# Scale search with turned tiles: differences by VectorE and GpSimd, block sums by TensorE

## The chip, the cores and the metric

The kernel runs on the eight cores of one Trainium2 chip, two cores to each of four sequences; every core computes 256 of a sequence's 512 rows and repeats the work that both need. The metric is the device time of the slowest core, in microseconds (us). A core has five engines with queues of their own: TensorE (PE, with its weight loads as PEld), VectorE (DVE), ScalarE (ACT), GpSimd (POOL) and SyncE (SP, which issues transfers). They run in order and meet by semaphores.

## The reference, cut to what matters

The program is eight residual blocks on x of 4x512x512: graph attention, a broadcast feed-forward block, latent attention, a feed-forward block with quantised weights, grouped attention, a mixture of experts, a learned graph, and a GELU feed-forward block. The change touches the quantisation of the fourth block's two weights (2048x512 and 512x2048):

```
SHRINKS = np.linspace(0.4, 1.0, 16)
wb = w.reshape(O, I // 64, 64)
amax = jnp.max(jnp.abs(wb), axis=-1, keepdims=True)
base = jnp.maximum(amax, 1e-08) / 15
for s in SHRINKS:
    scale = base * s
    deq = jnp.clip(jnp.round(wb / scale), -15, 15) * scale
    err = jnp.sum((deq - wb) ** 2, axis=-1, keepdims=True)
    upd = err < best_err
    best_err = jnp.where(upd, err, best_err)
    best_scale = jnp.where(upd, scale, best_scale)
deq = jnp.clip(jnp.round(wb / best_scale), -15, 15) * best_scale
```

For each block of 64 weights, sixteen scales are tried and the one with the least squared error is kept. This needs no activations, so it can be done at any time before the fourth block.

## The kernel before, in words

`ScaleSearch` spreads the search over the earlier stages. The weights are 16 tiles of 128 partitions by 1024 columns; each tile holds 16 blocks a partition and is tried with 16 scales, so there are 256 steps. Work is cut into slots: slot i of an engine does that engine's part of step i less a fixed lag. Each stage writes its own instructions and calls `search.slots(...)` between them with a number of slots, so the order on each engine is written out by hand. The graph stage has 56 slots (eight first, then two a head and two at the borders, one after each half of a round), the broadcast feed-forward stage 100 (32 while its weights are split into halves, four to each of eight pieces, then 16 in each of its four steps, and 4), the preparation of the latent attention's weights 59, and the latent attention the rest, four to a head. Every stage ends with a barrier of all engines.

A step before: GpSimd makes an 8-bit level from the scaled absolute weights (L288, `ss_below`), at most six ahead. TensorE forms the difference of level times scale and weight in PSUM, in two halves of 512 columns; each has two matmuls of 64 output rows on the weights, which are kept as a high and a low float16 half stacked on the partitions (L311, `ss_stack`), and two on the levels read as 8-bit floats (L314). ScalarE squares each half from PSUM to SBUF (L358). VectorE sums the squares over blocks of 64 (L394, `ss_errors`). Lags are 1, 2 and 4 slots. Four PSUM banks serve as a ring, two in the latent stage.

Once per tile: ScalarE takes the absolute value (L321), VectorE finds the block maxima and scales the tile (`build_unit`, L368 to L372), ScalarE takes the high half (L325) and issues two pairs of transfers that stack the halves, VectorE takes the low half (L378), and later chooses the best scale (`choose`, L443 to L448).

Other names in what follows. In the graph stage a head's scores are masked by VectorE (L907), turned into exponentials by ScalarE (L829), turned by TensorE (L757, 16 transposes) and copied from PSUM by VectorE (L925) and ScalarE (L845), before L769 multiplies them. In the feed-forward stage VectorE takes the low half of each weight piece (L1206, 128x2048, eight times) and L1232 is one of its instructions on a single row. In the latent stage L1678 normalises scores. After the search, in the fourth block, L1976 (VectorE) turns levels into weights. In a late stage L2115 and L2121 (GpSimd) subtract two tiles, and L2297 (TensorE) multiplies with 32 output rows, in groups of columns of the array, as the broadcast block's `WAYS` do.

## Time and profile before

| | us |
|---|---|
| median of the 2 runs shown | 1308.58 |
| the two runs | 1281.28 and 1335.89 |
| the profiled execution | 1280.42 |
| its span on the slowest core (6) | 1278.6 |
| spans of the eight cores | 1263.8 to 1278.6 |
| VectorE busy | 917.7 (72%) |
| TensorE matmuls busy | 909.7 (71%) |
| ScalarE busy | 665.7 (52%) |
| GpSimd busy | 402.0 (31%) |

Busy times are of core 6. A group of instructions is named by its line in the kernel, its engine, the operation, and output<-input tiles with their sizes (partitions x columns). In rows by stretch, the numbers are the stretch, its length, each engine's busy time with the number of instructions, then TensorE's granted clock (1 is the upper level), the busy share of the transfer engines and GB/s. In the rows of waits, the engine and tile that waited are followed by whom they waited for: us in total, times, the longest. Rows of single lines show ns at least, in the median and at most. In the timeline a row has its start, its length, the engine, the line, and the idle time ahead of it in brackets.

### The profile page before, as it was taken

How to read it: one execution, taken by the hardware profiler on the slowest of the kernel's cores; microseconds unless marked ns; L12 is line 12 of the kernel's file. 1: busy time of each engine (PE TensorE's matmuls, PEld its weight loads, DVE VectorE, ACT ScalarE, POOL GpSimd, SP SyncE). 2: the span in 40 equal slices, each digit the busy share in tenths (PEclk: the TensorE clock that was granted, in tenths of full speed). 3: DMA queues.
4: the chain of work that ended last, by engine and by line, in shares of the span. 5: the costliest groups of instructions: out<-in, count | busy, mean ns of one | idle time of the engine just before them, and what ended most of it. 6: DMA issues, size and time to landing. Idle time of an engine off the chain costs nothing. (4 is left out here: it accounts for less than half of the span.)

```text
span 1278.6 us, 15680 instructions; the slowest of 8 cores (1263.8 to 1278.6 us)
## 1 busy us (share of the span) xinstructions
PE 909.7 (71%) x5216; PEld 447.6 (35%) x5224; DVE 917.7 (72%) x1512; ACT 665.7 (52%) x1252; POOL 402.0 (31%) x377
## 2 busy tenths in 40 slices
PE   2677679886445577775798567788766686867947
PEld 1233234332222122222442223444435552325624
DVE  5557782777689489989988768978958786754750
ACT  2667543664466166664587455543655423853522
POOL 3522110220536055552655333300000005952900
PEclk9778778677568788887899889999877786987979
DMA  7200100001642111112841100001220002423500
GB/s 213 59 1 0 25 9 1 26 9 26 199 141 80 33 34 34 34 34 104 282 134 34 58 1 18 1 1 66 99 98 21 1 1 87 145 75 111 157 9 17
DMA packets 27105, 79.14 MB, mean 62 GB/s; under 512 B 4593, under 2 KB 6258, under 8 KB 23058
## 3 DMA queue, kind: packets, MB, share of 16 engines
q1 hardware_dynamic: 20610, 67.38, 16.6%
q10 hardware_dynamic: 6416, 10.76, 3.2%
q8 instruction: 43, 0.70, 0.2%
q14 instruction: 36, 0.29, 0.1%
HBM read 69.20 MB, written 0.52 MB: 55 GB/s over the span
## 5 line engine op out<-in xcount | busy, mean ns | idle before, releaser
L288 POOL TENSOR_SCALAR ss_below<-ss_unit 128x1024 uint8<-128x1024 f32 x256 | 286.7, 1120 | 491.0 <-PE psum L314 416.5
L311 PE MATMUL psum<-ss_stack,ss_minus 128*64 128x512 f16 x1024 | 244.6, 435 | 144.3 <-ACT ss_error L358 115.2
L394 DVE TENSOR_REDUCE ss_errors<-ss_error 128x16 f32<-128x1024 f32 x256 | 298.8, 1211 | 40.8 <-ACT ss_error L358 36.4
L358 ACT ACTIVATE ss_error<-psum 128x512 f32<-128x512 f32 x512 | 272.6, 610 | 72.3 <-PE psum L314 42.6
L314 PE MATMUL psum<-ss_below,ss_add 128*64 128x512 fp8e4 x1024 | 242.5, 429 | 0.0
L311 PEld LDWEIGHTS psum<-ss_stack,ss_minus 128*64 128x64 f16 x1024 | 71.2, 117 | 306.3 <-issue 242.2
L314 PEld LDWEIGHTS psum<-ss_below,ss_add 128*64 128x64 bf16 x1024 | 75.0, 120 | 30.3 <-issue 17.0
L2218 POOL CAST gq_ident<-ident 128x128 f16<-128x128 f32 x1 | 0.3, 291 | 232.1 <-POOLq L64 232.1
L769 PE MATMUL psum<-gat_probs_t,gat_feat 128*64 128x512 f32 (+1 forms) x128 | 56.5, 597 | 12.4 <-ACT gat_sum_t L853 12.4
L925 DVE COPY gat_probs_t<-psum 128x512 f32<-128x512 f32 (+1 forms) x32 | 17.7, 552 | 53.0 <-PE psum L757 53.0
L1769 DVE MAX8 th_top<-th_work 128x8 f32<-128x512 f32 x80 | 54.8, 685 | 0.1
L1771 DVE MATCH_REPLACE8 th_work<-th_top,th_work 128x512 f32<-128x512 f32 x80 | 54.0, 676 | 0.0
L2418 DVE TENSOR_REDUCE gq_nmx<-psum 128x1 f32<-128x512 f32 x64 | 41.4, 685 | 12.4 <-PE psum L2271 12.4
L757 PE MATMUL psum<-ident,gat_scores 128*128 128x128 f32 x192 | 33.7, 322 | 22.4 <-DVE gat_probs_t L925 16.2
L2121 POOL TENSOR_TENSOR w_low<-s_whole,w_high 128x512 bf16<-128x512 f32 x32 | 37.4, 1200 | 34.9 <-ACT w_high L2107 34.9
L2356 ACT ACTIVATE gq_probs_t<-psum 128x512 f32<-128x512 f32 x64 | 36.2, 604 | 6.8 <-PE psum L2282 6.8
L845 ACT ACTIVATE gat_probs_t<-psum 128x512 f32<-128x512 f32 (+1 forms) x32 | 15.7, 491 | 45.8 <-PE psum L757 45.7
L1594 PE MATMUL psum<-out_weights,lat_lat_t 128*128 128x512 f32 x64 | 33.7, 676 | 7.1 <-DVE x_own L1704 4.7
L820 ACT ACTIVATE gat_scores<-psum,gat_self 128x512 f32<-128x512 f32 x48 | 29.5, 687 | 17.1 <-PE psum L736 17.1
L757 PEld LDWEIGHTS psum<-ident,gat_scores 128*128 128x128 f32 x192 | 24.6, 161 | 35.5 <-DVE gat_probs_t L925 20.5
L769 PEld LDWEIGHTS psum<-gat_probs_t,gat_feat 128*64 128x64 f32 x128 | 21.1, 170 | 43.1 <-issue 37.8
L829 ACT ACTIVATE gat_scores<-gat_scores,gat_nmx 128x512 f32<-128x512 f32 x48 | 34.3, 742 | 3.4 <-DVE gat_nmx L912 3.4
(441 smaller groups left out, 1870.8 us busy)
## 6 DMA issues: line engine op xcount, KB each, us to landing
ss_w<-in_w_quantised SPq DMA_DIRECT2D x16, 512.0 KB, 3.8
ss_stack<-ss_halves ACTq DMA_DIRECT2D x64, 128.0 KB, 2.6
bf_whole<-in_d_w SPq DMA_DIRECT2D x4, 1024.0 KB, 5.8
le_store<-in_d_w SPq DMA_DIRECT2D x4, 1024.0 KB
lw_wq<-in_Wq SPq DMA_DIRECT2D x4, 1024.0 KB, 8.0
out_weights<-in_Wo SPq DMA_DIRECT2D x4, 1024.0 KB, 6.8
ss_w<-in_w_quantised SPq DMA_DIRECT2D x4, 1024.0 KB, 4.9
ss_unit<-in_w_quantised SPq DMA_DIRECT2D x4, 1024.0 KB, 5.6
```

The costliest lines, as they stand in the source:

```text
L288: self.nc.gpsimd.tensor_scalar(self.below[:, n % self.RING, :], self.unit[:, g % self.UNITS, :], -1.0 / (FIRST + s), QMAX, ALU.mult, ALU.a ...
L311: nc.tensor.matmul(acc[half(row), :], self.minus[:], self.stack[:, g % self.UNITS, row, at], start=True, stop=False)
L314: last = nc.tensor.matmul(acc[half(row), :], self.add[:, s, half(row)], self.below[:, n % self.RING, at].bitcast(F8), start=False, stop=True)
L358: self.nc.scalar.activation(self.error[:, n % self.ERRORS, k * 512:(k + 1) * 512], self.psum[:, self.bank_of[2 * n + k], :], ACT.Square, b ...
L394: nc.vector.tensor_reduce(self.errors[:, g % 2, :, s], self.blocks(self.error[:, n % self.ERRORS, :]), AX.X, ALU.add).then_inc(self.summed, 1)
L757: last = nc.tensor.transpose(psum[:, TURNED[m % 2], t * P:(t + 1) * P], scores[:, h % RING, t, m * P:(m + 1) * P], ident[:])
L769: last = nc.tensor.matmul(psum[half, PV, 0:nt * P], feat[:, m, h * FO:(h + 1) * FO], probs_t[:, h % 2, m, 0:nt * P], start=(m == 0), stop= ...
L1769: self.nc.vector.max(self.top[:, t, :], self.work[:, t, :]).then_inc(self.taken, 1)
L1771: self.nc.vector.match_replace(self.work[:, t, :], self.top[:, t, :], self.work[:, t, :], LOWEST).then_inc(self.taken, 1)
L2121: self.nc.gpsimd.tensor_tensor(low, place, high, ALU.subtract).then_inc(self.low_ready, 1)
L2356: nc.scalar.activation(probs_t[:, p % PROBS, 1 - n % 2, n // 2 * 2:n // 2 * 2 + 2, :].rearrange("p m n -> p (m n)"), psum[:, TRANSPOSED + ...
L2418: nc.vector.tensor_reduce(nmx[:, p % 2, t, half:half + 1], psum[:, NATURAL + u % RING, :], AX.X, ALU.max, negate=True).then_inc(maxed, 1)
```

## The change

The whole search is done on turned tiles. VectorE scales the absolute weights in place (`ss_w`), TensorE transposes the tile in eight 128x128 pieces, and ScalarE copies them to `ss_unit` in two halves, so that the 64 weights of a block now lie on partitions. A step is then:

- GpSimd makes the level (L300 in the new kernel), as before up to six ahead, now limited by the differences that still read a buffer.
- The difference level times scale less weight goes to SBUF in float: by VectorE in one SCALAR_TENSOR_TENSOR (L324) for 14 of 16 scales, by GpSimd in two instructions (L313, L316) for scales 5 and 13.
- ScalarE squares 1024 columns in place (L415).
- TensorE sums over the partitions of a block: four float32 matmuls of 32 output rows by 256 columns (L377), with a matrix of ones and zeros that puts scale s on its own rows, accumulated in one PSUM bank over the 16 scales. The lags are 1, 2 and 5 slots.

Once per tile ScalarE copies the sums (128x256), TensorE turns them with two transposes, and VectorE chooses from PSUM. The float16 halves, their stack and its 64 transfers are gone. Two PSUM banks, 6 and 7, are used in all stages. The error buffers are seven instead of five. The load of a tile moves from slot 6 to slot 12 on SP's queue. The numbers of slots in the stages are as they were.

```diff
@@ constants
-    ADD, SQUARE, SUM = 1, 2, 4
+    DIFFER, SQUARE, SUM = 1, 2, 5
     RING = 6
-    ERRORS = 5
+    ERRORS = 7
+    ROWS = 32
+    BANK_PAIR = (6, 7)
+    BY_POOL = (5, 13)
@@ sp_slot
-        if at == 6 and g + 3 < self.GROUPS:
+        if at == 12 and g + 3 < self.GROUPS:
             self.load(sp, g + 3)
@@ GpSimd
-            wait(pool, self.unit_ready, g + 1)
-            wait(pool, self.differed, 2 * (n - self.RING + 1))
-            self.nc.gpsimd.tensor_scalar(self.below[:, n % self.RING, :], self.unit[:, g % self.UNITS, :],
-                                         -1.0 / (FIRST + s), QMAX, ALU.mult, ALU.add).then_inc(self.rounds, 1)
+            wait(pool, self.unit_ready, 2 * (g + 1))
+            self.wait_differences(pool, i - self.RING)
+            self.nc.gpsimd.tensor_scalar(self.level[:, i % self.RING, :], self.unit[:, g % self.UNITS, :],
+                                         1.0 / (FIRST + s), QMAX, ALU.mult, ALU.min).then_inc(self.rounds, 1)
+        n = i - self.DIFFER
+        if 0 <= n < self.STEPS and self.of_pool(n):
+            self.differ_pool(pool, n)
+    def differ_pool(self, pool, n):
...
+        pool.wait_ge(self.rounds, n + 1)
+        wait(pool, self.summed, n - self.ERRORS + 1)
+        nc.gpsimd.tensor_scalar(error, self.level[:, n % self.RING, :], float(FIRST + s), None,
+                                ALU.mult).then_inc(self.multiplied, 1)
+        pool.wait_ge(self.multiplied, self.differences(n, True))
+        nc.gpsimd.tensor_tensor(error, error, self.unit[:, g % self.UNITS, :],
+                                ALU.subtract).then_inc(self.differed[1], 1)
@@ VectorE
+    def differ(self, dve, n):
...
+        dve.wait_ge(self.rounds, n + 1)
+        wait(dve, self.summed, n - self.ERRORS + 1)
+        self.nc.vector.scalar_tensor_tensor(self.error[:, n % self.ERRORS, :], self.level[:, n % self.RING, :],
+                                            float(FIRST + s), self.unit[:, g % self.UNITS, :],
+                                            ALU.mult, ALU.subtract).then_inc(self.differed[0], 1)
-            dve.wait_ge(self.squared, 2 * n + 2)
-            nc.vector.tensor_reduce(self.errors[:, g % 2, :, s],
-                                    self.blocks(self.error[:, n % self.ERRORS, :]),
-                                    AX.X, ALU.add).then_inc(self.summed, 1)
@@ TensorE
-            for row in range(2):
-                nc.tensor.matmul(acc[half(row), :], self.minus[:], self.stack[:, g % self.UNITS, row, at],
-                                 start=True, stop=False)
-            for row in range(2):
-                last = nc.tensor.matmul(acc[half(row), :], self.add[:, s, half(row)],
-                                        self.below[:, n % self.RING, at].bitcast(F8), start=False, stop=True)
+        pe.wait_ge(self.squared, n + 1)
+        columns = self.error[:, n % self.ERRORS, :].rearrange("p (k q n) -> p q k n", k=2, q=4)
+        for q in range(4):
+            last = self.nc.tensor.matmul(
+                self.sum_place(g, slice(q * self.ROWS, (q + 1) * self.ROWS)),
+                self.pick[:, s, :], columns[:, q], start=(s == 0), stop=(s == SHRINKS - 1))
@@ TensorE, once per tile: turn_unit in slots 7 and 10, turn_sums in slot 13
+            last = nc.tensor.transpose(self.psum[:, bank, q * P:(q + 1) * P], self.wt[:, g % 2, at:at + P],
+                                       self.ident[:])
@@ ScalarE
-            self.nc.scalar.activation(self.error[:, n % self.ERRORS, k * 512:(k + 1) * 512],
-                                      self.psum[:, self.bank_of[2 * n + k], :],
-                                      ACT.Square, bias=QMAX * (FIRST + n % SHRINKS)).then_inc(self.squared, 1)
+        self.wait_difference(act, n)
+        error = self.error[:, n % self.ERRORS, :]
+        self.nc.scalar.activation(error, error, ACT.Square).then_inc(self.squared, 1)
```

On VectorE, in the preparation of the latent attention's weights (one tile of 16 scales), before and with the change:

```order
L394 TENSOR_REDUCE ss_errors<-ss_error 128x16 x8
L368 TENSOR_REDUCE ss_base<-ss_w 128x16
L369 TENSOR_SCALAR ss_base<-ss_base 128x16
L370 TENSOR_SCALAR ss_runit<-ss_base 128x16
L371 RECIPROCAL ss_runit<-ss_runit 128x16
L372 TENSOR_TENSOR ss_unit<-ss_w,ss_runit 128x1024
L394 TENSOR_REDUCE ss_errors<-ss_error 128x16 x3
L378 TENSOR_TENSOR ss_halves<-ss_unit,ss_halves 128x1024
L394 TENSOR_REDUCE ss_errors<-ss_error 128x16 x5
```

```order
L324 SCALAR_TENSOR_TENSOR ss_error<-ss_level,ss_unit 128x1024 x5
L423 TENSOR_REDUCE ss_base<-ss_w 128x16
L424 TENSOR_SCALAR ss_base<-ss_base 128x16
L425 TENSOR_SCALAR ss_runit<-ss_base 128x16
L426 RECIPROCAL ss_runit<-ss_runit 128x16
L427 TENSOR_TENSOR ss_w<-ss_w,ss_runit 128x1024
L324 SCALAR_TENSOR_TENSOR ss_error<-ss_level,ss_unit 128x1024 x9
```

Sixteen reductions have become fourteen two-input instructions, and the low half is gone.

On GpSimd in the same stage stood one row, 59 levels. Now the start of the stage reads:

```order
L300 TENSOR_SCALAR ss_level<-ss_unit 128x1024 x3
L313 TENSOR_SCALAR ss_error<-ss_level 128x1024
L316 TENSOR_TENSOR ss_error<-ss_error,ss_unit 128x1024
L300 TENSOR_SCALAR ss_level<-ss_unit 128x1024 x8
L313 TENSOR_SCALAR ss_error<-ss_level 128x1024
L316 TENSOR_TENSOR ss_error<-ss_error,ss_unit 128x1024
L300 TENSOR_SCALAR ss_level<-ss_unit 128x1024 x8
```

A difference in two passes stands behind every eighth level.

On TensorE, one head of the graph stage's first layer, before and with the change:

```order
L757 MATMUL psum<-ident,gat_scores 128x128 x16
L736 MATMUL psum<-gat_nb_rows,gat_select 128x512
L311 MATMUL psum<-ss_stack,ss_minus 64x512 x2
L314 MATMUL psum<-ss_below,ss_add 64x512 x2
L311 MATMUL psum<-ss_stack,ss_minus 64x512 x2
L314 MATMUL psum<-ss_below,ss_add 64x512 x2
L769 MATMUL psum<-gat_probs_t,gat_feat 64x512 x4
```

```order
L798 MATMUL psum<-ident,gat_scores 128x128 x16
L777 MATMUL psum<-gat_nb_rows,gat_select 128x512
L377 MATMUL psum<-ss_error,ss_pick 32x256 x4
L810 MATMUL psum<-gat_probs_t,gat_feat 64x512 x4
L377 MATMUL psum<-ss_error,ss_pick 32x256 x4
```

A slot's eight matmuls before the heads' own have become four of half the columns and half the rows.

## Rows read from the trace of the kernel before

**Rows 1.** The page's head: span, and each engine's busy time and share.
```profile
span 1278.6 us, 15680 instructions; the slowest of 8 cores (1263.8 to 1278.6 us)
PE 909.7 (71%) x5216; PEld 447.6 (35%) x5224; DVE 917.7 (72%) x1512; ACT 665.7 (52%) x1252; POOL 402.0 (31%) x377
```

**Rows 2.** Busy time by stretch, core 6; columns as explained above.
```profile
35.00:322.00 287.00, 220.82 (x944) 99.66 (x944) 191.97 (x374) 157.30 (x325) 62.84 (x56) 0.77 0.06 16
331.00:412.00 81.00, 42.40 (x256) 18.30 (x256) 68.83 (x61) 50.95 (x76) 45.23 (x38) 0.71 0.51 163
429.00:580.00 151.00, 111.95 (x832) 38.46 (x832) 125.98 (x185) 87.96 (x165) 67.08 (x63) 0.83 0.13 36
598.00:715.00 117.00, 100.76 (x664) 46.49 (x664) 98.50 (x102) 86.14 (x159) 65.39 (x59) 0.95 0.46 149
722.00:866.00 144.00, 106.31 (x566) 50.04 (x566) 115.36 (x168) 73.15 (x151) 45.00 (x41) 0.92 0.06 17
```

**Rows 3.** Waits over the whole span: us in total, times, longest.
```profile
POOL ss_below L288 <- PE psum L314: 416.5, 156, 32.2
PE psum L311 <- ACT ss_error L358: 115.2, 82, 6.1
DVE gat_probs_t L925 <- PE psum L757: 53.0, 25, 14.4
```

**Rows 4.** Timeline in the graph stage, 115 to 120 us, ScalarE and TensorE.
```profile
115.65 0.23 ACT L829 ACTIVATION_READ_ACCUMULATOR gat_scores<-gat_scores,gat_nmx 128x1 f32 x1
117.44 0.40 PE L311 MATMUL psum<-ss_stack,ss_minus 128*64 128x512 f16 x1
119.68 1.09 PE L757 MATMUL psum<-ident,gat_scores 128*128 128x128 f32 x8
```

**Rows 5.** Groups by line: busy us, mean ns, idle before.
```profile
L394 DVE TENSOR_REDUCE ss_errors<-ss_error 128x16 f32<-128x1024 f32 x256 | 298.8, 1211 | 40.8 <-ACT ss_error L358 36.4 <-PEq L64 4.1
L378 DVE TENSOR_TENSOR ss_halves<-ss_unit,ss_halves 128x1024 f16<-128x1024 f32 x16 | 22.1, 1378 | 1.1 <-ACT ss_halves L325 1.1
```

**Rows 6.** Single lines of VectorE and GpSimd: least, median, most ns.
```profile
L1976 DVE SCALAR_TENSOR_TENSOR qw_w<-ss_error,qw_negative x8: 2277/2278/2293, 963.7 to 991.1; 128x2048 f32<-128x2048 int8 x8
L445 DVE SCALAR_TENSOR_TENSOR ss_errors<-ss_errors,ss_shrink x16: 424/1140/1159, 171.5 to 879.2; 128x256 f32<-128x256 f32 x16
L288 POOL TENSOR_SCALAR ss_below<-ss_unit x256: 1047/1047/3218, 34.9 to 829.7; 128x1024 uint8<-128x1024 f32 x128
```

**Rows 7.** Timeline of TensorE: two search pairs, and eight matmuls of 32 rows.
```profile
605.09 0.41 PE L314 MATMUL psum<-ss_below,ss_add 128*64 128x512 fp8e4 x2
605.30 0.41 PE L311 MATMUL psum<-ss_stack,ss_minus 128*64 128x512 f16 x2
...
1091.04 0.64 PE L2297 MATMUL psum<-gq_probs_t,gq_v_one 128*32 128x256 f32 x8
```

**Rows 8.** Subtractions of two tiles on GpSimd: least, median, most ns.
```profile
L2115 POOL TENSOR_TENSOR down_low<-s_whole,down_high x12: 1154/1159/1997, 1114.3 to 1140.7; 128x512 bf16<-128x512 f32 x12
L2115 POOL TENSOR_TENSOR gate_low<-s_whole,gate_high x4: 3090/3096/3106, 1077.3 to 1091.2; 128x1536 bf16<-128x1536 f32 x4
```

**Rows 9.** Timeline of VectorE and GpSimd where they meet, at 46 and 412 us.
```profile
45.89 5.28 POOL L288 TENSOR_SCALAR ss_below<-ss_unit 128x1024 uint8<-128x1024 f32 x4
47.08 2.05 DVE L378 TENSOR_TENSOR ss_halves<-ss_unit,ss_halves 128x1024 f16<-128x1024 f32 x1
...
412.18 1.22 DVE L378 TENSOR_TENSOR ss_halves<-ss_unit,ss_halves 128x1024 f16<-128x1024 f32 x1
412.68 1.62 POOL L288 TENSOR_SCALAR ss_below<-ss_unit 128x1024 uint8<-128x1024 f32 x1 [5.99 <-PE psum L314]
```

**Rows 10.** Timeline of GpSimd: the same levels in two successive feed-forward steps.
```profile
452.60 5.68 POOL L288 TENSOR_SCALAR ss_below<-ss_unit 128x1024 uint8<-128x1024 f32 x5 [1.01 <-PE psum L314]
486.57 5.68 POOL L288 TENSOR_SCALAR ss_below<-ss_unit 128x1024 uint8<-128x1024 f32 x5 [1.01 <-PE psum L314]
```

**Rows 11.** A line of VectorE in the feed-forward steps: least, median, most ns.
```profile
L1232 DVE TENSOR_TENSOR le_store<-le_store,bf_rows x5: 680/680/681, 427.7 to 539.9; 1x512 f32<-1x512 f32 x5
```

205 lines of the change are left out of this document (108 added, 97 removed).

## The prediction, as it was put on record before the run

> **What bounds the kernel now.** I read the page's first part, then the busy time by stretch, the waits, single lines with their extremes, and pieces of the timeline. The profiled execution took 1280.42 us (span 1278.6 on core 6); no engine is busy for more than 72% of it [rows 1], so the stages have to be read one by one. The search runs in five stretches [rows 2]: the graph stage (35 to 322, 56 slots), the feed-forward stage while its weights are split (331 to 412, 32 slots) and during its four steps (429 to 580, 64 slots), the weights of the latent stage (598 to 715, 59 slots), and the latent stage itself (722 to about 866, the last 41). VectorE is busy 67%, 85%, 83%, 84% and 80% of them, in this order. TensorE is at 77% in the first and 86% in the fourth. In the waits, GpSimd idles for 416.5 us behind TensorE's differences, TensorE waits 115.2 us for ScalarE's squares to empty a bank, and VectorE 53.0 us for turned probabilities [rows 3]. So VectorE is the fullest engine, and in the graph stage the search's matmuls stand between ScalarE's exponentials and the turn that they release: exponentials end at 115.9, TensorE is at search matmuls from 117.4, and turns only at 119.7 [rows 4].
>
> **What goes and what comes, per slot of one scale.** VectorE loses a reduction of 1.21 us [rows 5], which reads one tile, and gains in 14 of 16 slots a SCALAR_TENSOR_TENSOR of two SBUF tiles. The nearest row is 2.28 us for 2048 columns with 8-bit and float inputs [rows 6]; against 0.42 us for 256 in the shortest L445, the slope is 1.04 ns a column and 1024 columns take 1.22 us. ScalarE loses two squares of 512 columns from PSUM for one of 1024 from SBUF. TensorE loses eight half-width matmuls, which start in pairs 0.21 us apart at the upper level (2.4 GHz) of the clock [rows 7], 0.86 us a slot and twice that at 1.2 GHz. It gains four float matmuls of 32 columns by 256: eight such took 0.64 us [rows 7], so 0.32 us, if their groups overlap as there. Its own work in other stages stays. GpSimd keeps its level, 1.05 us, and in slots 5 and 13 adds a multiplication (a level's 1.05) and a subtraction of two tiles: 1.16 us for 512 columns and 3.10 for 1536 [rows 8] give 2.13 for 1024.
>
> Per tile of 16 scales VectorE also drops the low half (1.38 us in the mean [rows 5]); ScalarE drops the high half and four DMA issues of the stack and copies 2x512 and 256 columns instead. TensorE gains ten transposes, about 1.3 us. I cost these at nothing on the path except VectorE's, since ScalarE is idle for 26% or more of each stretch [rows 2]. SP's next load moves from slot 6 to slot 12, still a slot group before it is read: nothing. GpSimd now waits for a free error buffer before its difference; behind it stand the next levels, but six of them are buffered: nothing. The opening stage is set by its similarities and loses two conversions beside them: nothing.
>
> **The term that decides: two-input instructions of VectorE against GpSimd.** L445, also a SCALAR_TENSOR_TENSOR of two SBUF tiles, takes 424 ns at best and 1140 in the median; a level takes 1047 in the median and up to 3218 [rows 6]. The timeline shows why. L378 starts at 47.08 within the second of four levels that began at 45.89; levels that are not held start 1.12 us apart (five take 5.68, a short wait included [rows 10]), so the second ends at 48.06, and L378 at 49.13, 1.07 us later. The four together last 5.28 us, where 3x1.12+1.05 = 4.41 would do: the third is done 0.90 after L378. The other way round, a level issued at 412.68 during L378 (412.18 to 413.40) ends at 414.30, 0.90 after it [rows 9]. They take turns: 1.07 us for a 1024-column instruction of VectorE, 0.90 for a level, 1.97 for the two. The reduction never paid this: its mean is 1.211 while GpSimd was running [rows 5]. The change makes 14 of 16 slots pay.
>
> Per tile the turn-taking work is 14x1.07 + 1.07 (scaling the tile) + 0.4 (choosing) = 16.5 on VectorE, 16x0.90 + 2x(0.90+1.98) = 20.2 on GpSimd, in all 36.7 us or 2.29 a slot. Here the Trainium skill's page "SBUF — State Buffer" (section "Who interferes with whom") speaks against the change: an instruction of VectorE with two SBUF inputs and one of GpSimd that reads SBUF exclude each other for the whole instruction. By its wording I would add whole durations, 14x1.22+1.6+16x1.05+2x3.18 = 41.6 us a tile or 2.60 a slot; the sum goes by the timeline's 2.29.
>
> **Stage by stage.**
> - Weights of the latent stage: VectorE does nothing but the search there, so the pair is wanted without a break: 59x2.29 = 135 us against 117 now, +18. Ends: -24 (VectorE alone, below) and +37 (2.60).
> - Splitting of the weights: 32x2.29 = 73 plus the eight subtractions L1206 of 2048 columns, 2.13 each (L1976's 2.28 for as many columns, less the 0.15 by which 1.07 is under 1.22) = 90, less the six levels GpSimd makes before VectorE starts (5.4): 85 us from 337.7, where 74 are spent now: +11. Ends -5 and +22.
> - The four steps: a step lasts 34.0 us now [rows 10]. Its 16 slots want 36.7 on the pair, and the stage's own instructions of 1x512, five at 0.68 as L1232 [rows 11], 3.4: 40.1, so +6 a step, +24. Ends -10 (VectorE's saving) and +50.
> - Latent stage: not saturated. GpSimd takes 41x0.90+5x2.88 = 51 us of 144. VectorE saves 10 us (44 reductions and two low halves against 38 differences) and I let half of the 38 differences, and six others, wait a level's 0.84 us: +21. Of the net 11, VectorE's idle 20% leaves about +6. Ends -8 and +25.
> - Graph stage: of VectorE's 53.0 us behind the turns the longest, 14.4, stands behind the layer's feature matmuls and stays [rows 3]. I take half of the remaining 39 as gone, since the search's matmuls shrink and now sum a scale that was squared three slots before: -20. Two slots a round on VectorE: savings of 9, waits of 12 for GpSimd, half on the chain: +2. Net -18; ends -40 and +10.
>
> Sum: -18+11+24+18+6 = +41, on 1280.4: **1321 us**. The two runs shown are 1281.28 and 1335.89; their median 1308.58 is the middle between them, and the profiled execution is like the faster one. Against that, 2% (about what can be told from no change) are 1255 and 1306.
>
> **Rivals.**
> 1. *Relief decides, faster.* GpSimd's six buffered levels could let it work where VectorE is at PSUM, at reductions or idle. VectorE alone would then need 98.5 less 59 reductions (71.4) and four low halves (5.5) and more by 52 differences of 1.22 (63.4), 85 us, in the latent weights; with ScalarE's 86 the stage takes about 93 (-24). Likewise -5 and -10 for the feed-forward stretches, -30 for the graph stage, -6 for the latent stage: 1205 us. For it: GpSimd waits 416.5 us on others now. Against: in the latent weights nothing else is there to hide behind. Chance 0.21. It decides if the new difference averages under 1.35 us.
> 2. *Half of the turns hidden, no change.* The waits cost half (+30) and the graph stage gives 30: 1280. Chance 0.17.
> 3. *Whole instructions exclude each other* (the page's rule named above, as a mechanism here: a waiting one starts all its fixed part after the other). 2.60 us a slot gives +37+22+50+12-14: 1387. Against: the 0.90 and 1.07 of the timeline. Chance 0.08.
> 4. *TensorE's clock falls.* With TensorE 52% busy, the weight-splitting stretch had a granted clock of 0.71 of the upper level, with 86% busy the latent weights 0.95 [rows 2]. With the matmuls gone the graph stage may run its turns at the lower level: eight transposes took 1.09 us [rows 4], two such per head, 16 heads, so up to 17 to 35 us longer, and its gain is gone: 1342. The same time would come out if the four column groups did not overlap, so that the change did not relieve TensorE. Together 0.10. The Trainium skill ("TensorE: Matmul & The Clock Gate", "What's actually happening") says that the engine's default is throttled and that activity releases it; the two stretches agree.
>
> **Numbers.** The forecast has 0.44, its own range 1295 to 1350. Slower by over 2%: 0.40 of that and rivals 3 and 4, about 0.58. Within 2%: rival 2 and the rest, 0.20. Faster: rival 1 and its neighbours, 0.22. The range for 8 in 10 reaches down to 1215, which takes in half of rival 1, and up to 1375, which leaves out rival 3.
>
> **What would show it.** The new VectorE difference averages 1.7 to 2.0 us in the latent weights, 1.22 at best; GpSimd's level goes from 1.12 to 1.5 or more. The latent weights last about 135 us, a step 40, the graph stage 270. TensorE's wait for squares disappears and its busy time drops by about 200 us. The forecast is wrong if VectorE's difference stays near 1.22, or if the turns' delay in the graph stage was worth much more than 20 us.

## The result, and the profile after

The changed kernel takes **1847.2 us** (median of 12 executions, 1838.8 to 1877.7) against 1284.8 for the kernel before (10 executions, beside it): a ratio of 1.445, with a 95% interval of 1.438 to 1.451. Some executions of a kernel run in a slower state (1 of the 12, 4 of the 10); the ratios here and below compare the others alone. The direction was forecast. The size was not: 1321 was predicted, with 1215 to 1375 as the range, and the excess is 562 us where 41 were worked out.

The head of the page of the changed kernel (answers to [rows 1]):

```profile
span 1846.6 us, 15556 instructions; the slowest of 8 cores (1830.6 to 1846.6 us)
PE 940.1 (51%) x5384; PEld 450.8 (24%) x5384; DVE 897.7 (49%) x1463; ACT 667.7 (36%) x1028; POOL 1377.0 (75%) x428
```

GpSimd is the fullest engine now, with 1377.0 us where it had 402.0; VectorE's work has hardly changed (897.7 for 917.7). Busy time by stretch (answers to [rows 2]; columns: stretch, its length, then PE, PEld, DVE, ACT and POOL, the granted clock of TensorE, transfers):

```profile
33.00:355.00 322.00, 208.40 (x944) 90.30 (x944) 197.28 (x366) 155.83 (x276) 260.86 (x70) 0.72 0.02 7
363.00:507.00 144.00, 35.82 (x264) 9.68 (x255) 62.02 (x48) 48.58 (x44) 141.27 (x35) 0.50 0.25 86
538.00:883.00 345.00, 122.11 (x910) 40.69 (x910) 141.42 (x198) 96.32 (x115) 327.65 (x83) 0.60 0.03 10
884.00:1195.00 311.00, 124.56 (x696) 51.51 (x691) 85.16 (x92) 85.60 (x106) 303.53 (x75) 0.59 0.16 53
1202.00:1415.00 213.00, 97.86 (x548) 47.66 (x547) 101.03 (x147) 68.27 (x106) 207.29 (x51) 0.66 0.02 7
```

In the last four stretches GpSimd is busy 95% to 98% of the time. It is the bound from 363 us on, and in the graph stage it has 81%. Single lines of the search (least, median, most ns):

```profile
L300 POOL TENSOR_SCALAR ss_level<-ss_unit x256: 3624/4662/5428, 32.8 to 1409.7; 128x1024 uint8<-128x1024 f32 x128
L313 POOL TENSOR_SCALAR ss_error<-ss_level x32: 2771/3810/3813, 63.9 to 1403.4; 128x1024 f32<-128x1024 uint8 x32
L316 POOL TENSOR_TENSOR ss_error<-ss_error,ss_unit x32: 2337/2338/2715, 67.8 to 1407.2; 128x1024 f32<-128x1024 f32 x32
L324 DVE SCALAR_TENSOR_TENSOR ss_error<-ss_level,ss_unit x224: 1210/1225/2105, 36.4 to 1413.4; 128x1024 f32<-128x1024 uint8 x112
```

Most of the miss stands in two of these rows. The level, which the prediction took over at 1.05 us [rows 6], takes 3.62 at the very best. The shapes and types are those of before; what differs is the second operation, min where the kernel before adds. The multiplication of GpSimd's own differences, also priced at 1.05, takes 2.77 at best. VectorE's new difference, on which the prediction spent its argument, is at 1.225 in the median. The waits (us in total, times, longest) show who stands behind whom:

```profile
DVE ss_error L324 <- POOL ss_level L300: 594.0, 157, 8.8
ACT ss_error L415 <- DVE ss_error L324: 407.6, 141, 5.8
ACT ss_error L415 <- POOL ss_error L316: 274.7, 27, 12.4
DVE gat_probs_t L966 <- PE psum L798: 52.6, 27, 14.2
```

In [rows 3] GpSimd waited 416.5 us for the differences of its levels. That wait is down to 18.3, and VectorE waits 594.0 us for levels: the queue has turned round. The last row is VectorE's wait for turned probabilities, 53.0 before. Two pieces of the timeline, in the feed-forward steps, GpSimd first and then VectorE (start, length, engine, line, idle time ahead of it):

```profile
641.87 3.81 POOL L313 TENSOR_SCALAR ss_error<-ss_level 128x1024 f32<-128x1024 uint8 x1
645.76 2.34 POOL L316 TENSOR_TENSOR ss_error<-ss_error,ss_unit 128x1024 f32<-128x1024 f32 x1
648.18 34.22 POOL L300 TENSOR_SCALAR ss_level<-ss_unit 128x1024 uint8<-128x1024 f32 x8
```

```profile
660.29 1.23 DVE L324 SCALAR_TENSOR_TENSOR ss_error<-ss_level,ss_unit 128x1024 f32<-128x1024 uint8 x1 [3.52 <-POOL ss_level L300]
665.03 1.22 DVE L324 SCALAR_TENSOR_TENSOR ss_error<-ss_level,ss_unit 128x1024 f32<-128x1024 uint8 x1 [3.52 <-POOL ss_level L300]
```

GpSimd works without a gap, 8 levels in 34.22 us and then 6.2 us for a difference. VectorE makes one difference in each 4.74 us and stands 3.52 of them. Each level meets one of these differences; its median, 4.662, is 1.04 above its least, about the 1.07 that the prediction had found for a level held by VectorE. VectorE pays next to nothing here: a two-input instruction of it that begins later within a slow level is not held, and doesn't hold. An L324 that began at 116.23 took 1.21 us, inside a level that ran from 114.23 for 3.63.

### The profile page after: what moved, and what is told of

It reads as the page before. It is cut to its first block and busy times, and to the rows that moved or that the text cites. A ratio compares the mean times of both kernels' runs of the same rounds, so it can differ in the third digit from the quotient of the medians.

```text
span 1846.6 us, 15556 instructions; the slowest of 8 cores (1830.6 to 1846.6 us)
## 1 busy us (share of the span) xinstructions
PE 940.1 (51%) x5384; PEld 450.8 (24%) x5384; DVE 897.7 (49%) x1463; ACT 667.7 (36%) x1028; POOL 1377.0 (75%) x428
## 3 DMA queue, kind: packets, MB, share of 16 engines
q1 hardware_dynamic: 20610, 67.38, 11.5%
## 5 line engine op out<-in xcount | busy, mean ns | idle before, releaser
L300 POOL TENSOR_SCALAR ss_level<-ss_unit 128x1024 uint8<-128x1024 f32 x256 | 1080.7, 4221 | 86.5 <-POOLq L63 48.4
L324 DVE SCALAR_TENSOR_TENSOR ss_error<-ss_level,ss_unit 128x1024 f32<-128x1024 uint8 x224 | 291.7, 1307 | 615.0 <-POOL ss_level L300 594.0
L415 ACT ACTIVATE ss_error<-ss_error 128x1024 f32<-128x1024 f32 x256 | 268.3, 1055 | 691.0 <-DVE ss_error L324 407.6
L377 PE MATMUL psum<-ss_error,ss_pick 128*32 128x256 f32 x2048 | 219.3, 536 | 319.0 <-ACT ss_error L415 289.0
L377 PEld LDWEIGHTS psum<-ss_error,ss_pick 128*32 128x32 f32 x2048 | 56.1, 133 | 468.7 <-ACT ss_error L415 339.7
L338 PE MATMUL psum<-ident,ss_w 128*128 128x128 f32 x128 | 33.8, 416 | 209.8 <-DVE ss_w L427 84.1
L313 POOL TENSOR_SCALAR ss_error<-ss_level 128x1024 f32<-128x1024 uint8 x32 | 115.0, 3595 | 24.8 <-PE psum L377 22.6
L316 POOL TENSOR_TENSOR ss_error<-ss_error,ss_unit 128x1024 f32<-128x1024 f32 x32 | 75.8, 2368 | 2.7
L798 PE MATMUL psum<-ident,gat_scores 128*128 128x128 f32 x192 | 34.4, 327 | 38.4 <-ACT gat_scores L870 20.0
L966 DVE COPY gat_probs_t<-psum 128x512 f32<-128x512 f32 (+1 forms) x32 | 17.7, 554 | 52.6 <-PE psum L798 52.6
L948 DVE CUSTOM_DVE_ANT_0 gat_scores<-gat_scores,xn_gat 128x512 f32<-128x512 f32 x48 | 42.3, 929 | 0.0
L1622 PE MATMUL psum<-lat_probs_t,lat_v_cur 128*128 128x256 f32 x128 | 36.7, 438 | 3.2 <-ACT lat_lat_t L1683 3.2
```

Source lines behind the costliest of these rows:

```text
L300: self.nc.gpsimd.tensor_scalar(self.level[:, i % self.RING, :], self.unit[:, g % self.UNITS, :], 1.0 / (FIRST + s), QMAX, ALU.mult, ALU.mi ...
L313: nc.gpsimd.tensor_scalar(error, self.level[:, n % self.RING, :], float(FIRST + s), None, ALU.mult).then_inc(self.multiplied, 1)
L316: nc.gpsimd.tensor_tensor(error, error, self.unit[:, g % self.UNITS, :], ALU.subtract).then_inc(self.differed[1], 1)
L324: self.nc.vector.scalar_tensor_tensor(self.error[:, n % self.ERRORS, :], self.level[:, n % self.RING, :], float(FIRST + s), self.unit[:, g ...
L338: last = nc.tensor.transpose(self.psum[:, bank, q * P:(q + 1) * P], self.wt[:, g % 2, at:at + P], self.ident[:])
L377: last = self.nc.tensor.matmul(self.sum_place(g, slice(q * self.ROWS, (q + 1) * self.ROWS)), self.pick[:, s, :], columns[:, q], start=(s = ...
```

## The experiments

Eleven more kernels tell the parts apart; version 3 below is the kernel of experiment 3, and so on. Diffs are against the changed kernel where nothing else is said. Times of stages below are from the timeline of each one's profiled execution.

**1. The form of the level alone.** The changed kernel with its level in the old form; the difference's sign and ScalarE's bias make up for it.

```diff
-                                         1.0 / (FIRST + s), QMAX, ALU.mult, ALU.min).then_inc(self.rounds, 1)
+                                         -1.0 / (FIRST + s), QMAX, ALU.mult, ALU.add).then_inc(self.rounds, 1)
-        nc.gpsimd.tensor_scalar(error, self.level[:, n % self.RING, :], float(FIRST + s), None,
+        nc.gpsimd.tensor_scalar(error, self.level[:, n % self.RING, :], -float(FIRST + s), None,
-                                            float(FIRST + s), self.unit[:, g % self.UNITS, :],
+                                            -float(FIRST + s), self.unit[:, g % self.UNITS, :],
-        self.nc.scalar.activation(error, error, ACT.Square).then_inc(self.squared, 1)
+        self.nc.scalar.activation(error, error, ACT.Square, bias=QMAX * (FIRST + n % SHRINKS)).then_inc(self.squared, 1)
```

> The changed kernel with the level written as before, mult by -1/scale and add of 15 (the clip falls to the 8-bit type), the differences scaled by minus the scale, and ScalarE's square with the bias as before. Theory A: the level falls from 4.22 to about 1.1 to 1.5 us, but the multiplication of the two-pass difference (mult and nothing, 3.60 us) stays; GpSimd needs 16x1.3+2x6.0 = 33 us a tile instead of 79.5, so the time falls by about 16x40 = 500 to 550 us, to 1300 to 1350. Rival B: the level stays above 3.5 us and the time within 2% of 1847.

Measured: 1382.5 us, ratio to before 1.080 (1.076 to 1.084). One ALU operation in one instruction is worth 465 of the 562 us.

**2. GpSimd's differences alone taken away**, the level left as in the change (`BY_POOL = ()`).

> The changed kernel with all sixteen differences on VectorE, the level with min as in the change. Theory A: GpSimd loses 32x(3.60+2.37) = 191 us and remains the bound with 16x4.22 = 67.5 us a tile, so about 1660. If GpSimd did not set the time but VectorE against GpSimd did, VectorE's two differences more would keep it within 2% of 1847.

Measured: 1704.4 us, ratio 1.332 (1.327 to 1.337), 143 us less than the change, and 44 more than expected. Here, where GpSimd is the bound, its 32 differences cost three quarters of their own length, 32 x (3.60 + 2.37) us = 191 us. VectorE does 32 instructions more in their place, which hold levels: a level averages 4.36 us here, against 4.22, and over 256 levels that is 36 us.

**3. Both.**

> Both edits: the level by mult and add, all sixteen differences on VectorE. Theory A with my prediction's taking of turns (1.07 us for a difference, 0.90 for a level): 14.4+18.6+0.4 = 33.4 us a tile or 2.1 a slot where VectorE is never idle, so the latent weights stage lasts about 123 us, and the whole about 1280 to 1300 (kernel before: 1285). If the turns cost little (rival 1 of the prediction), about 1205 to 1230 and a mean difference under 1.35 us.

Measured: 1331.7 us, ratio 1.040 (1.034 to 1.045), 32 us above the expected range. The form was the greatest part, not all: 52 us above the kernel before are left. In its latent weights (633 to 770 us), the group of differences, and a saturated piece of the timeline of VectorE and of GpSimd:

```profile
L324 DVE SCALAR_TENSOR_TENSOR ss_error<-ss_level,ss_unit 128x1024 f32<-128x1024 uint8 x59 | 103.2, 1814 | 9.4 <-PE psum L377 8.0 <-PEq L63 1.3
```

```profile
658.97 13.73 POOL L300 TENSOR_SCALAR ss_level<-ss_unit 128x1024 uint8<-128x1024 f32 x7 [1.23 <-DVE ss_error L324]
659.88 13.90 DVE L324 SCALAR_TENSOR_TENSOR ss_error<-ss_level,ss_unit 128x1024 f32<-128x1024 uint8 x7
```

Seven pairs take 13.73 on the one and 13.90 on the other: 1.96 to 1.99 us a pair. The prediction's turn-taking said 1.07 + 0.90 = 1.97. The Trainium skill's page "SBUF — State Buffer" (section "Who interferes with whom"), by which whole instructions exclude each other, would have 1.22 + 1.05 = 2.27 by the durations of this case; here the measurement decides for 1.97.

**4. The forms measured by themselves.** The changed kernel with twelve GpSimd instructions added in the opening stage.

```diff
+        runs = [(u8(1), src, 0.1, QMAX, ALU.mult, ALU.add, full, full),
+                (u8(2), src, 0.1, QMAX, ALU.mult, ALU.min, full, full),
...
+                (out(5), u8(0), 0.1, None, ALU.mult, None, full, full),
+                (out(6), src, 0.1, QMAX, ALU.mult, ALU.min, part, part),
+                (out(6), src, 0.1, QMAX, ALU.mult, ALU.add, part, rest),
+                (u8(5), src, 0.1, QMAX, ALU.mult, ALU.subtract, full, full)]
```

> The changed kernel with twelve more GpSimd instructions of one scalar form in the opening stage, each on 128x1024 of a constant tile, after one another: float to 8-bit with multiply-add, multiply-min, multiply-max, multiply alone; float to float with multiply-add, multiply-min, multiply alone; 8-bit to float with multiply-add, multiply alone; float to float on 256 columns with multiply-min and multiply-add; float to 8-bit with multiply-subtract. The search and the result are as in the change. Theory A (the operations name a slow or a fast path of GpSimd): the multiply-add forms take about 1.05 us, the multiply-min form to 8-bit about 3.6 or more and multiply alone about 2.8 or more, whatever types they read and write. Theory B (it is the types: an 8-bit result or source is slow): float-to-float is 1.05 for all three operations, and 8-bit to float slow with multiply-add too. Theory C (it is contention with VectorE): all twelve take about 1.05 us wherever VectorE idles. 256 columns show whether what is added is per column (about a quarter) or per instruction.

Six of the twelve (rows of single lines, one instruction each, with its start): multiply-min to 8 bit; float to float, multiply-add and then multiply-min; the same two on 256 columns, min first; multiply-subtract to 8 bit.

```profile
L321 POOL TENSOR_SCALAR ss_level<-ss_error x1: 3625/3625/3625, 5.4 to 5.4; 128x1024 uint8<-128x1024 f32 x1
L321 POOL TENSOR_SCALAR ss_error<-ss_error x1: 1044/1044/1044, 15.7 to 15.7; 128x1024 f32<-128x1024 f32 x1
L321 POOL TENSOR_SCALAR ss_error<-ss_error x1: 3629/3629/3629, 16.8 to 16.8; 128x1024 f32<-128x1024 f32 x1
L321 POOL TENSOR_SCALAR ss_error<-ss_error x1: 1584/1584/1584, 28.3 to 28.3; 128x256 f32<-128x256 f32 x1
L321 POOL TENSOR_SCALAR ss_error<-ss_error x1: 405/405/405, 29.9 to 29.9; 128x256 f32<-128x256 f32 x1
L321 POOL TENSOR_SCALAR ss_level<-ss_error x1: 3634/3634/3634, 30.4 to 30.4; 128x1024 uint8<-128x1024 f32 x1
```

The kernel took 1843.5 us in its one execution, as the changed kernel does. All twelve, in us:

| | f32 to 8 bit | f32 to f32 | 8 bit to f32 | f32 to f32, 256 columns |
|---|---|---|---|---|
| multiply, add | 1.05 | 1.04 | 1.09 | 0.41 |
| multiply, min | 3.63 | 3.63 | | 1.58 |
| multiply, max | 3.63 | | | |
| multiply, subtract | 3.63 | | | |
| multiply alone | 2.78 | 2.82 | 3.62 | |

Theory A holds: only multiply-add is fast, whatever the types. B and C fall; VectorE had done nothing yet when the first multiply-min took 3.63 (its first instruction starts at 9.19).

Two of the twelve don't show the price of their form. The multiplication alone from 8 bits ran from 24.59 to 28.20 and began under an instruction of VectorE (L654, 23.64 to 25.58); the same form in experiment 1 (L313) takes 2.77 at least and 2.79 in the median of 32, so reading 8 bits costs nothing. Multiply-min on 256 columns began at 28.28, just behind the start of two two-input instructions of VectorE:

```profile
28.25 1.49 DVE L665 TENSOR_TENSOR op_product<-gat_w,gat_scores 128x512 f32<-128x512 f32 x2
```

So its 1.58 may be partly a wait; against 3.63 for 1024 it gives at least 2.7 ns a column, and doesn't show a fixed part. For a multiplication alone that can be done: 0.53 us for 128 columns (L280 of the kernel before, shown further below; its output is bf16) and 2.78 for 1024 give 2.5 ns a column and 0.2 us besides. Multiply-add has (1.04 - 0.41) / 768 = 0.8 ns a column and the same 0.2.

**5. The converse: the kernel before with its level in the new form.** One edit, in L288, from multiply-add to multiply-min, with the scale's sign turned; the scales chosen are then not the reference's.

> The kernel before with one edit: its level is made with multiply-min, as in the change, instead of multiply-add. The levels mean something else then, so the scales chosen are not the reference's; all else is the kernel before. Theory A (the form of GpSimd's instruction alone sets 3.6 to 4.2 us): L288 takes 3.6 us or more without any two-input instruction of VectorE beside it, 256 of them 920 to 1080 us; in the latent weights 59 levels need 210 us or more where 117 are spent, and the time is 1480 to 1600. Rival (the slowness comes from contention with VectorE's new instructions): L288 keeps 1.05 us and the time 1280.

Measured: 1558.4 us, ratio 1.216 (1.210 to 1.221).

```profile
L288 POOL TENSOR_SCALAR ss_below<-ss_unit 128x1024 uint8<-128x1024 f32 x256 | 933.6, 3647 | 149.1 <-PE psum L314 92.4 <-POOLq L64 38.4
```

The mean is 3.65 us where the kernel before had 1.12. So the form is slow in a kernel that has none of VectorE's two-input differences, and it costs 276 us there (0.2155 of the kernel before). It also parts the 4.22 us of the changed kernel: 3.65 are the form, 0.57 the turns with VectorE, which now fall on the engine that is the bound.

**6. The kernel that the prediction priced.** As in 1, and the first pass of GpSimd's differences in multiply-add form too.

```diff
-        nc.gpsimd.tensor_scalar(error, self.level[:, n % self.RING, :], float(FIRST + s), None,
-                                ALU.mult).then_inc(self.multiplied, 1)
+        nc.gpsimd.tensor_scalar(error, self.level[:, n % self.RING, :], -float(FIRST + s), QMAX * (FIRST + s),
+                                ALU.mult, ALU.add).then_inc(self.multiplied, 1)
```

> The changed kernel with all of GpSimd's scalar instructions in the form that the kernel before used, multiply and add: the level as 15 - x/s (its scale negative and 15 added back in the difference), the first pass of GpSimd's own differences as level times -s plus 15s. This is the kernel that the prediction priced. If the prediction's other terms hold, L313 falls from 3.1 us (level form alone changed, 1382 us) to 1.0 to 1.5, and the time is 1321 us, give or take 15; the run with only the level's form changed was 1382 and the one without GpSimd's differences 1332, so between them, and below 1332 if the division of the differences is worth having. Rival (an 8-bit source is slow in any form): L313 stays near 2.8 us and the time near 1380. Rival (the level is what costs, the two passes are not on the path): 1382 stays although L313 falls.

ScalarE's bias is left out for these differences, which the diff doesn't show. Measured: 1368.1 us, ratio 1.067 (1.061 to 1.073). Of the 526 us between forecast and result, 479 are the two prices; with both forms as fast as assumed, the forecast would still have been 47 us low. Its groups:

```profile
L324 DVE SCALAR_TENSOR_TENSOR ss_error<-ss_level,ss_unit 128x1024 f32<-128x1024 uint8 x224 | 381.3, 1743 | 44.0 <-POOL ss_level L300 29.5 <-PE psum L377 9.7 <-PEq L63 4.3
L316 POOL TENSOR_TENSOR ss_error<-ss_error,ss_unit 128x1024 f32<-128x1024 f32 x32 | 94.2, 2944 | 2.7
L313 POOL TENSOR_SCALAR ss_error<-ss_level 128x1024 f32<-128x1024 uint8 x32 | 46.1, 1440 | 85.9 <-PE psum L377 84.3
```

The multiplication is down from 3.14 to 1.44, and it saves 14 us. But the version without any difference on GpSimd is 36 us faster still: my expectation, 1321 give or take 15 and in any case below 1332, was wrong. The last row says where GpSimd stands, 84.3 us for TensorE to free an error buffer; so it starts when TensorE has done its part of the slot, which here is also when the head's own work goes on. In the graph stage (GpSimd, then VectorE, then ScalarE):

```profile
277.27 1.04 POOL L313 TENSOR_SCALAR ss_error<-ss_level 128x1024 f32<-128x1024 uint8 x1 [9.88 <-PE psum L377]
278.40 2.35 POOL L316 TENSOR_TENSOR ss_error<-ss_error,ss_unit 128x1024 f32<-128x1024 f32 x1
...
279.12 2.18 DVE L949 CUSTOM_DVE_ANT_0 gat_scores<-gat_scores,xn_gat 128x512 f32<-128x512 f32 x1
281.23 1.51 DVE L949 CUSTOM_DVE_ANT_0 gat_scores<-gat_scores,xn_gat 128x512 f32<-128x512 f32 x1
...
283.75 0.72 ACT L871 ACTIVATE gat_scores<-gat_scores,gat_nmx 128x512 f32<-128x512 f32 x1 [1.30 <-DVE gat_nmx L954]
```

L949 is the masking of scores (L907 before, L948 in version 3), itself an instruction with two SBUF inputs, and the head's exponentials wait for it. It takes 0.69 us when GpSimd is idle, and here 2.18 behind a subtraction and 1.51 behind a level. Its group in version 3 and in this one:

```profile
L948 DVE CUSTOM_DVE_ANT_0 gat_scores<-gat_scores,xn_gat 128x512 f32<-128x512 f32 x48 | 33.9, 756 | 0.9 <-issue 0.9
```

```profile
L949 DVE CUSTOM_DVE_ANT_0 gat_scores<-gat_scores,xn_gat 128x512 f32<-128x512 f32 x48 | 46.7, 1020 | 1.1 <-issue 1.1
```

That is 12.8 us more, and 2.2 more in the small instruction behind it (L954: 4.9 us against 2.7). The heads fall behind version 3 in steps where a difference of GpSimd meets them (4.0 us around 237, 3.0 around 277), to 15.0 at the last head (start of L963, 304.9 against 289.9); 1.8 of the 15.0 stand from the opening stage (first level at 41.1 against 39.3). So what GpSimd's differences cost in this stage is for the most part that they hold the stage's own work, not the search's.

**7. The turns taken away.** Version 3, with VectorE's second input in PSUM: two banks filled with zeros. The kernel leaves the weights out of its first 214 differences.

```diff
+        if n == 0:
+            self.chain.done(self.nc.vector.memset(self.psum[:, 4:6, :], 0.0))
+        other = self.unit[:, g % self.UNITS, :] if n >= 214 else self.psum[:, 4:6, :].rearrange("p a n -> p (a n)")
-                                            float(FIRST + s), self.unit[:, g % self.UNITS, :],
+                                            -float(FIRST + s), other,
```

> The version with the level in multiply-add form and all differences on VectorE (1332 us), with the second input of VectorE's difference read from two banks of PSUM, filled with zeros once, instead of the tile of weights in SBUF; the last 42 differences, in the latent stage where the banks are wanted, read SBUF as before. It leaves the weights out of the differences, so the scales chosen are not the reference's. Theory (VectorE with two SBUF inputs and GpSimd take turns, 1.07 and 0.90 us): with one input in SBUF the turns are gone. L324 averages 1.2 to 1.35 us instead of 1.59, the level 1.05 to 1.2 instead of 1.63, the latent weights take 95 to 110 us instead of 137, the four steps 150 to 170 instead of 194, and the time is 1230 to 1280. Rival (the excess of L324 is the level's 8-bit input or its own cost, not the turns): L324 and the level stay near 1.6, and the time near 1332. Rival (the turns go but the time was not theirs: ScalarE's squares of SBUF or TensorE's sums are the next bound): the means fall, the time stays above 1300.

Measured: 1242.0 us, ratio 0.969 (0.963 to 0.974).

```profile
L300 POOL TENSOR_SCALAR ss_level<-ss_unit 128x1024 uint8<-128x1024 f32 x256 | 288.4, 1127 | 474.3 <-DVE ss_error L327 344.9 <-POOLq L63 75.0 <-ACT ss_unit L394 40.5
L327 DVE SCALAR_TENSOR_TENSOR ss_error<-ss_level,psum 128x1024 f32<-128x1024 uint8 x214 | 248.9, 1214 | 4.6 <-PE psum L380 2.7 <-PEq L63 1.3
```

The difference falls from 1.59 to 1.214, the level from 1.63 to 1.13, and 90 us go. A difference that was slow in itself would not have given the level back its speed as well. The same section of "SBUF — State Buffer" in the Trainium skill says that a VectorE instruction with at most one input in SBUF, outside the modes in which it uses two ports, doesn't contend with GpSimd; these two rows agree.

**8. The finding put to use, with the whole computation.** Version 3 again, in which ScalarE copies each turned tile once more, into two free banks of PSUM, and VectorE reads it there for scales 3 to 15 of the first 13 tiles.

```diff
+        weights = self.unit[:, g % self.UNITS, :]
+        if g < self.PLACED and s >= self.AHEAD:
+            dve.wait_ge(self.placed, g + 1)
+            weights = self.place()
...
+        if at == 1 and g < self.PLACED:
+            act.wait_ge(self.unit_ready, 2 * (g + 1))
+            self.wait_differences(act, n)
+            self.nc.scalar.activation(self.place(), self.unit[:, g % self.UNITS, :], ACT.Copy).then_inc(self.placed, 1)
```

> The whole computation, with the probe's finding put to use. Levels in multiply-add form, all differences on VectorE, and for tiles 0 to 12 ScalarE copies the turned tile once to two banks of PSUM (one copy of 1024 columns, about 1.06 us a tile, behind the last difference of the tile before), from which VectorE reads it for scales 3 to 15; scales 0 to 2, and the last three tiles, read SBUF. Theory (two SBUF inputs of VectorE take turns with GpSimd): 169 of 256 differences are free of the turns; the probe with 214 such took 1242 us and the version with none 1332, so by the count 1332 - 90x169/214 = 1261, and the waits for the copy add a little: 1250 to 1275, faster than the kernel before (1285). Rival (the copy is on the path: VectorE stands at scale 3 of each tile for ScalarE): VectorE waits over 1 us a tile for the copy, and the time is 1275 to 1300. Rival (the probe was fast because it read zeros or one place only): the mean of the differences stays at 1.5 us or more, 1330.

Measured: 1261.6 us, ratio 0.983 (0.979 to 0.988): the count gave 1261. Both kinds of difference stand in one trace:

```profile
L334 DVE SCALAR_TENSOR_TENSOR ss_error<-ss_level,psum 128x1024 f32<-128x1024 uint8 x169 | 198.0, 1214 | 6.6 <-ACT psum L424 2.5 <-PEq L63 1.3 <-POOL ss_level L303 1.3
L334 DVE SCALAR_TENSOR_TENSOR ss_error<-ss_level,ss_unit 128x1024 f32<-128x1024 uint8 x87 | 126.5, 1495 | 18.9 <-POOL ss_level L303 12.3 <-PE psum L387 3.4 <-PEq L63 3.0
```

**9. The same from scale 1 on** (`AHEAD = 1`).

> The version with the weights in PSUM and no difference on GpSimd (1262 us), with VectorE reading PSUM from scale 1 on instead of scale 3, for the same 13 tiles. If each difference taken out of the turns is worth what the 214 were (90/214 = 0.42 us), 26 more are worth 11 us: 1251. Rival (scale 1 then waits for ScalarE's copy, which stands behind the last difference of the tile before and a square): VectorE waits 1 to 2 us a tile for the copy, and the time stays at 1262 or rises to 1275.

Measured: 1245.4 us, ratio 0.973 (0.969 to 0.977). That is 6 us under the count; VectorE's waits for the copy come to 8.0 us in all, in 2 places, so the rival doesn't hold. This version computes the whole of the reference and is faster than both kernels, by 2.7% than the one before.

**10. GpSimd's differences put back into version 8**, in the fast form.

> The same with GpSimd's differences for scales 5 and 13, in multiply-add form (the change with its two prices taken away). GpSimd then has 16 x 1.05 and 2 x (1.05 + 2.34) = 23.6 us a tile, and VectorE 14 x 1.22 and about 7 us of its other work = 24 instead of 26.5. Theory (without turns, and with its form fast, GpSimd has room for two differences): the same time as without them or up to 20 us less, 1235 to 1270. Rival (the subtraction of two SBUF tiles on GpSimd takes 2.34 us and more and stands before the next levels; with turns it cost 36 us, 1368 against 1332): 10 to 40 us more than without them, 1270 to 1305; the graph stage shows it first, as it did there (297 against 282 us).

Measured: 1289.9 us, ratio 1.006 (1.003 to 1.008): 28 us more than without them, so the rival held, although GpSimd has time to spare (43% busy). The graph stage ends 10.7 us later (331.1 against 320.4), and the masking of scores takes 43.7 us against 32.2: experiment 6's mechanism, with 143 of VectorE's 224 differences free of turns. Splitting takes 5.3 us more, the four steps 5.8 and the latent weights 9.6. In the latent weights the same holding falls on the search's own instructions: there (600 to 703 us in version 8, 622 to 735 here) the differences that still read SBUF average:

```profile
L334 DVE SCALAR_TENSOR_TENSOR ss_error<-ss_level,ss_unit 128x1024 f32<-128x1024 uint8 x15 | 24.2, 1664 | 0.0
```

```profile
L334 DVE SCALAR_TENSOR_TENSOR ss_error<-ss_level,ss_unit 128x1024 f32<-128x1024 uint8 x14 | 29.5, 2156 | 0.0
```

and the scaling of a tile goes from 1.33 to 1.99 us, an instruction of the choice (L500, here L501) from 0.61 to 1.43. VectorE does seven differences fewer there and is still busy for 101.3 us instead of 96.6.

**11. The same with eight error buffers** (`ERRORS = 8`).

> The version with GpSimd's differences and the weights in PSUM (1290 us) with eight error buffers instead of seven, so that a difference may start one slot of TensorE's sums earlier. Theory (GpSimd's difference of 3.4 to 3.8 us starts only when the sum of step n-7 has freed its buffer, ScalarE stands in order at its square, and behind that square stand the stage's exponentials; in the graph stage this costs 8 to 15 us): the wait of GpSimd's multiplication for TensorE (87.9 us) becomes shorter, the graph stage 3 to 8 us shorter, the time 1275 to 1286. Rival (the 28 us of GpSimd's differences come from elsewhere, taking turns or GpSimd's 3.4 us being 2.8 times VectorE's 1.22): 1290 stays within 3.

Measured: 1279.3 us, ratio 0.998 (0.995 to 1.001), 11 us less. The wait of GpSimd's multiplication for the sums, without and with the eighth buffer:

```profile
POOL ss_error L316 <- PE psum L387: 87.9, 14, 17.3
```

```profile
POOL ss_error L316 <- PE psum L387: 45.1, 7, 17.1
```

One buffer halves the wait and gives back 11 of the 28 us. The time is as expected, the graph stage's gain of 2.8 us (331.1 to 328.3) is just under the 3 to 8 expected. The masking is down to 38.5 us, but another two-input instruction of the stage (L990) is up from 5.5 to 8.4: starting earlier moves the meeting to other instructions. My expectation put the cost on ScalarE's square in order; no row shows that as the greater part (ScalarE waits for GpSimd's subtractions 7.3 us in all with seven buffers, 6.9 with eight).

## Why the prediction was right or wrong

The stages of the versions against the kernel before, in us. The columns are the end of the graph stage; from there to the first step; the four steps; from there to the start of the latent stage; from there to the third normalisation; the rest. Each row adds up to the difference of the spans. The first column holds the opening stage too, whose length differs from core to core of one execution (the search's first level starts at 30.6 to 38.7 us in the kernel before), so differences of 2 or 3 us in it show nothing. Counted from that first level, in the median of the eight cores, the graph stage takes 285.6 us before, 322.7 with the change, 296.4 in version 6, 282.0 in version 3 and 277.8 in version 7.

| | graph | splitting | steps | latent weights | latent | rest | sum |
|---|---|---|---|---|---|---|---|
| before | 323.9 | 105.2 | 168.0 | 125.2 | 279.8 | 276.5 | 1278.6 |
| predicted | -18 | +11 | +24 | +18 | +6 | 0 | +41 |
| the change | +31.5 | +77.5 | +176.5 | +193.9 | +89.3 | -0.7 | +568.0 |
| 6, as priced | +14.1 | +19.7 | +31.5 | +33.3 | -5.4 | -6.1 | +87.1 |
| 3, without GpSimd's differences | -2.7 | +11.8 | +25.7 | +20.4 | -8.5 | -3.4 | +43.3 |
| 7, without turns | -7.7 | +3.5 | -7.5 | -17.5 | -11.5 | +2.9 | -37.8 |
| 9, whole computation | -7.6 | +5.2 | -6.9 | -14.4 | -9.7 | -0.7 | -34.1 |

- **"GpSimd keeps its level, 1.05 us": wrong, and it decides.** The diff shows the second operation go from add to min, and I carried the duration over because shape and types were the same. It measured 4.22 in the mean, 3.65 without VectorE's part. The "multiplication (a level's 1.05)" of the same passage, L313, measured 3.60. A tile then costs GpSimd 16 x 4.22 + 2 x (3.60 + 2.37) = 79.5 us where 20.2 stood. Experiments 1, 4 and 5 show it from three sides. (The 20.2 are shares of turns; in whole durations the prediction's prices come to 23.2.) No case, rival or bound held it, since neither price was bounded at all.
- **A row of the trace could have warned.** In the kernel before, `ss_add` is made in the opening stage by a multiplication without a second operation, on 128 columns. At the level's 1 ns a column that is 0.13 us and a fixed part; 256 columns with multiply-add took 0.41 in experiment 4. Its line reads:

```profile
L280 POOL TENSOR_SCALAR ss_add<-ident x16: 525/530/1373, 3.6 to 13.9; 128x128 bf16<-128x128 f32 x16
```

- **The subtraction**, 2.13 from the slope of [rows 8], measured 2.34 at best: close, and the right kind of row.
- **Turns of 1.07 and 0.90: right**, by the 1.97 a pair of experiment 3 and by the 90 us that leave with the second SBUF input in experiment 7. As a forecast of the changed kernel it came to nothing, because VectorE's difference isn't the bound there: 1.31 us in the mean, not 1.7 to 2.0. By the prediction's own sign that mean, under 1.35, would have spoken for relief and a faster kernel; it meant that VectorE stood and waited. Of the 562 us, the turns make up a part mainly through the 0.57 that they add to each level, an estimated 146 us over 256 levels.
- **The sum over a stage: too low by its form.** I counted what both engines want of the pair, 2.29 a slot, as if each filled the other's pauses. Version 3 makes a cleaner test, since all is on VectorE: 16 x 1.97 + 1.5 is 33.0 a tile, 2.06 a slot, 122 us for 59; the stage took 137. VectorE's reduction, its small instructions and its reading of PSUM take 3.8 us a tile more (15.3 in the stage), and it idles for 11.7 us there; in these times GpSimd gets at most six levels ahead. Version 6 took 150 where 135 stood, 2.54 a slot. The whole-instruction rival's 2.60 (its terms add up to 41.8 a tile, or 2.62) is near that total, though not by its mechanism: the pair itself goes at 1.97.
- **The graph stage's -18: wrong.** "Half of the remaining 39" did not go: VectorE's wait for turns is 52.6 us in the change. The gap of [rows 4] did close; in version 6 the transposes follow the exponentials at once:

```profile
104.65 0.20 ACT L871 ACTIVATION_READ_ACCUMULATOR gat_scores<-gat_scores,gat_nmx 128x1 f32 x1
104.90 0.33 PE L799 MATMUL psum<-ident,gat_scores 128*128 128x128 f32 x1 [1.60 <-ACT gat_scores L871]
```

  But TensorE stood 1.60 us idle ahead of them, and versions 3 and 7 end the stage only 2.7 and 7.7 us earlier (3.6 and 7.8 by the medians above). I had read a gap between two engines as time on the path. Which work sets a head's length there in its place was not tried by a run. With GpSimd's differences the stage ends 14.1 later: for them I had asked who in the search waits, and answered "six of them are buffered: nothing"; those that wait are the stage's own instructions with two SBUF inputs, which the turn-taking term left out.
- **TensorE's relief: over-read.** I took the eight rows of L2297 [rows 7], 0.64 us, for eight matmuls. A float matmul leaves two records: the search's 1024 matmuls stand as x2048. A slot's four therefore take 0.64 us at the upper level of the clock, not 0.32, against 0.86 before. The group:

```profile
L377 PE MATMUL psum<-ss_error,ss_pick 128*32 128x256 f32 x2048 | 219.3, 536 | 319.0 <-ACT ss_error L415 289.0 <-PEq L63 28.8 <-ACT gat_feat L878 0.7
```

  In version 3 TensorE's busy time is 876.3 us, 33 less than before, not 200 less. Nor did its wait for squares disappear: 115.2 us before, it is 70.4 in version 3, 83.4 in version 6 and, in the row above, 289.0 in the change.
- **Rival 1, relief:** GpSimd's buffered levels did not hide the turns; in versions 6 and 3 the difference averages 1.74 and 1.59, not under 1.35. What a search without turns is worth is shown by versions 7 and 9, which take them away by another edit: 1242 to 1245 us, not 1205, for the most part because the graph stage gives 8 and not 30.
- **Rival 4, the clock:** the graph stage's granted clock went from 0.77 [rows 2] to 0.72, the latent weights' from 0.95 to 0.59, with TensorE waiting for squares. No case of its own is needed for that: transposes in the graph stage, L757 before and L798 now, have means of 322 and 327 ns. The rival's count was high too: L757 has 192 instructions, 24 groups of eight and not 32, since the second layer has one group a head.

## What to carry to other kernels

A duration belongs to an instruction with its operations, not to its shape: when a diff changes an ALU operation or drops one on GpSimd, look for a row with just that form, and if there is none, bound the price upwards by the slowest row a column on that engine (here L280, 0.53 us for 128 columns). Before moving work onto VectorE with two SBUF inputs, see whether one of them can sit in PSUM; here one extra copy of ScalarE per tile turned a loss of 4.0% into a gain of 2.7%. An idle engine isn't a free one: GpSimd, 43% busy, still cost 28 us with two differences of sixteen. Its long instruction with two SBUF inputs held two-input instructions of VectorE: the stage's own in the graph stage, the search's own in the latent weights. Ask of moved work not only who waits in its own chain, but who takes turns with it in every stage in which it runs.
